# First stage of a four-stage transformer kernel: PSUM banks, the operand of a difference and the engine of a shift changed

**Profile.** How to read it: one execution, slowest core, us unless ns; L and a number is a source line. 1 busy time by engine, 2 the same in 40 slices (tenths; PEclk the granted TensorE clock), 3 DMA queues, 4 the chain that set the end, 5 groups by cost and what they waited for, 6 DMA issues and landing times. The chain is left out here.

```text
span 1296.7 us, 16118 instructions
## 1 busy us (share of the span) xinstructions
PE 1108.9 (86%) x5200; PEld 655.8 (51%) x5200; DVE 913.4 (70%) x1933; ACT 658.2 (51%) x1204; POOL 261.1 (20%) x294
## 2 busy tenths in 40 slices
PE   4798888885999999786888888888979968999996
PEld 1222233322666667443455555555556636766774
DVE  2778888884878777675857677675775627787775
ACT  1233333443654555388356565665655646555553
POOL 1444444451000000030122122111212220000000
PEclk9888888886899999888688898998999988999999
DMA  5000000000242322246967568675756302312321
GB/s 189 0 1 1 0 0 0 1 1 1 66 131 66 98 99 66 37 142 169 307 166 203 133 175 204 166 199 136 204 136 148 76 27 105 130 67 81 117 66 65
DMA packets 45502, 129.04 MB, mean 100 GB/s; under 512 B 6512, under 2 KB 8560, under 8 KB 38768
## 3 DMA queue, kind: packets, MB, share of 16 engines
q1 hardware_dynamic: 43376, 127.53, 34.8%
q10 hardware_dynamic: 2048, 0.53, 0.2%
HBM read 88.72 MB, written 36.70 MB: 97 GB/s over the span
## 5 line engine op out<-in xcount | busy, mean ns | idle before, releaser
L1457 DVE TENSOR_REDUCE attn_maxima<-attn_ps_p 128x1 f32<-128x512 f32 (+3 forms) x235 | 146.0, 637 | 101.9 <-PE attn_ps_p L965 87.0
L1834 ACT ACTIVATE moe_hidden<-moe_ps_h 128x512 f32<-128x512 f32 x128 | 76.4, 597 | 147.3 <-PE moe_ps_y L1772 145.7
L1376 POOL TENSOR_SCALAR_AFFINE_SELECT attn_probs<-attn_probs 128x512 f32<-128x512 f32 x128 | 85.1, 700 | 319.0 <-ACT attn_probs L1209 319.0
L960 PE MATMUL attn_ps_p<-attn_stack 96*128 96x384 f32 (+3 forms) x341 | 121.3, 399 | 9.9 <-DVE attn_maxima L1457 9.0
L1956 DVE TENSOR_TENSOR moe_gated<-moe_ps_y,moe_gate_all 128x512 f32<-128x512 f32 x106 | 73.1, 690 | 75.6 <-issue 46.8
L1008 PE MATMUL attn_ps_q<-attn_stack 128*128 128x128 f32 (+3 forms) x343 | 109.7, 384 | 11.3 <-DMA attn_stack<-attn_neg_max 8.6
L1754 PE MATMUL moe_ps_h<-moe_x_high,moe_w_high 128*128 128x512 f32 x256 | 107.5, 420 | 0.0
L1457 DVE TENSOR_REDUCE attn_maxima<-attn_ps_t 128x1 f32<-128x384 f32 (+3 forms) x117 | 74.4, 636 | 45.6 <-PE attn_ps_t L965 43.6
L585 POOL TENSOR_TENSOR rwkv_rs<-rwkv_recept,rwkv_state 128x512 f32<-128x512 f32 x64 | 76.3, 1193 | 136.2 <-DVE rwkv_state L664 132.7
L1756 PE MATMUL moe_ps_h<-moe_x_high,moe_w_low 128*128 128x512 f32 x256 | 103.1, 403 | 0.0
L1755 PE MATMUL moe_ps_h<-moe_x_low,moe_w_high 128*128 128x512 f32 x256 | 102.8, 402 | 0.0
(11 more groups left out here) (256 smaller groups left out, 2452.0 us busy)
## 6 DMA issues: line engine op xcount, KB each, us to landing
moe_gate_all<-moe_gates SPq DMA_DIRECT2D x128, 256.0 KB, 4.9
attn_kept<-attn_parts SPq DMA_DIRECT2D x16, 1536.0 KB, 7.9
attn_stack<-attn_kept SPq DMA_DIRECT2D x64, 384.0 KB
attn_stack<-attn_kept SPq DMA_DIRECT2D x64, 192.0 KB
attn_value<-attn_values SPq DMA_DIRECT2D x5, 1792.0 KB, 12.0
attn_values<-attn_early SPq DMA_DIRECT2D x2, 1792.0 KB, 5.6
attn_values<-attn_probs SPq DMA_DIRECT2D x2, 1792.0 KB, 21.6
experts_in_w<-in_w SPq DMA_DIRECT2D x2, 1024.0 KB, 11.2
```

What stands on the lines that cost most here:

```text
L960: return mm(tiles(m)[:, i, :], stack[0][q][0:ROWS, h + i, t * P:(t + 1) * P], stack[1][q][0:ROWS, h + i, 0:(t + 1) * P], **flags)
L1376: nc.gpsimd.affine_select(out=tile, in_=tile, compare_op=ALU.is_ge, fill=0.0, base=0, pattern=[[0, 4], [1, P]], channel_multiplier=-1).the ...
L1457: nc.vector.tensor_reduce(maxima[:, u % 2, h:h + heads, t], tiles, AX_X, ALU.max).then_inc(g_free, 1)
```

**Old kernel.**

| | before |
|---|---|
| time, median of 3 runs | 1296.38 us (1288.96 to 1299.49) |
| time of the profiled execution | 1298.49 us |
| its span in the trace | 1296.7 us |
| mean granted TensorE clock | 0.912 |
| TensorE matmul busy | 1108.9 us, 86% |
| VectorE busy | 913.4 us, 70% |
| ScalarE busy | 658.2 us, 51% |
| GpSimd busy | 261.1 us, 20% |

**Reference program.**

```python
x = x + _L0_attn_a_ref(_layernorm(x), ...)   # the first stage, below
x = x + _L0_ffn_ref(_layernorm(x), ...)
x = x + _L0_attn_b_ref(_layernorm(x), ...)
x = x + _L0_ffn_ref(_layernorm(x), ...)

def _L0_attn_a_ref(x, ...):                  # 16 heads of K = 8 channels
    xs = jnp.pad(x, ((0, 0), (1, 0), (0, 0)))[:, :-1]
    xx = xs - x
    xxx = x + xx * time_maa_x
    m = jnp.tanh(xxx @ time_maa_w1).reshape(Bc, Tc, 5, TM_DIM)
    m = jnp.einsum('btfe,fec->fbtc', m, time_maa_w2)
    xw = x + xx * (time_maa_w + mw)          # and so xk, xv, xr, xg
    r, k, v = xr @ W_r, xk @ W_k, xv @ W_v
    g = jax.nn.silu(xg @ W_g)
    w = time_decay + jnp.tanh(xw @ time_decay_w1) @ time_decay_w2
    y = _wkv6(r, k, v, w, time_faaaa)        # S = S * exp(-exp(w)) + k v, read out by r
    yn = groupnorm(y) * ln_gamma + ln_beta
    return yn * g @ W_o
```

**Change tried.** It gives the spread values two PSUM banks, and TensorE makes the spread of slot n + 1 at the head of slot n instead of at its end. The turned rows are written to the second product bank, so that the number of banks stays the same; the turn waits for the last reader of that bank. The difference xx takes the unshifted operand from PSUM instead of from the copy in SBUF (it still waits for the copy). VectorE's mean is made with the negative sign, and GpSimd multiplies it by rstd right after it made rstd; VectorE's operation for the shift is gone.

```diff
--- before.py
+++ after.py
@@ -193,7 +193,7 @@
         self.statistics(v, b)
         self.scale(v, b, wait_free)
 
-    def statistics(self, v, b, batch=None):
+    def statistics(self, v, b, batch=None, negative=False):
         nc, step, batch = self.nc, Steps(v, self.order, b, 3), b if batch is None else batch
         for t in range(TC):
             last = nc.vector.bn_stats(self.stats[:, t, :], self.x[:, bass.ds(batch * T + t * P, P)])
@@ -202,7 +202,7 @@
         even, odd = self.stats[:, :, 0:3], self.stats[:, :, 3:6]
         nc.vector.tensor_tensor(self.sums[:], even, odd, ALU.add)
         step(nc.vector.tensor_tensor(self.gap[:], even[:, :, 1], odd[:, :, 1], ALU.subtract))
-        nc.vector.tensor_scalar(self.mean[:], self.sums[:, :, 1], 0.5, None, ALU.mult)
+        nc.vector.tensor_scalar(self.mean[:], self.sums[:, :, 1], -0.5 if negative else 0.5, None, ALU.mult)
         nc.vector.scalar_tensor_tensor(self.gap_square[:], self.gap[:], 0.25, self.gap[:], ALU.mult, ALU.mult)
         step(nc.vector.tensor_scalar(self.inner[:], self.sums[:, :, 2], 1.0 / C, LN_EPS, ALU.mult, ALU.add))
         nc.vector.tensor_tensor(self.var_eps[:], self.inner[:], self.gap_square[:],
@@ -286,9 +286,11 @@
         inv_std = sb("inv_std", [P, T])
         z = sb("z", [P, T])
 
-        ps_t, ps_v, ps_y, ps_s = ps("ps_t"), ps("ps_v"), ps("ps_y"), ps("ps_s")
+        ps_v = [ps("ps_v0"), ps("ps_v1")]
+        ps_y, ps_s = ps("ps_y"), ps("ps_s")
         ps_m = [ps("ps_m0"), ps("ps_m1")]
         ps_p = [ps("ps_p0"), ps("ps_p1")]
+        ps_t = ps_p[1]
 
         prepared = sem("prepared")
         turned = sem("turned")
@@ -327,8 +329,10 @@
             loads.wait(pe)
             pe.wait_ge(prepared, 1)
 
-            def turn(b):
+            def turn(b, first):
                 pe.wait_ge(norm.normed, b + 1)
+                if not first:
+                    pe.wait_ge(dve_free, b * BY_DVE)
                 for t in range(TC):
                     last = nc.tensor.transpose(ps_t[:, t * P:(t + 1) * P], norm.xn[:, t * P:(t + 1) * P], ident[:])
                 last.then_inc(turned, 1)
@@ -338,8 +342,6 @@
                 out = ps_p[n % 2]
                 if n == 0 and not first:
                     pe.wait_ge(act_free, b * BY_ACT)
-                if n == 1 and not first:
-                    pe.wait_ge(dve_free, b * BY_DVE)
                 if 2 <= n <= 6:
                     pe.wait_ge(act_free, b * BY_ACT + n - 1)
                 if n >= 7:
@@ -384,12 +386,12 @@
                 j = ORDER[n]
                 if n == 0:
                     pe.wait_ge(dve_free, b * BY_DVE + 1)
-                if not (first and n == 0):
-                    pe.wait_ge(kv_ready, b * J + n)
+                if not (first and n < 2):
+                    pe.wait_ge(kv_ready, b * J + n - 1)
                 rows = slice(0, HALF) if j < 4 else slice(HALF, P)
                 takes = spread[rows, (j % 4) * P:(j % 4 + 1) * P]
-                mm(ps_v[:], takes, v_high[rows, s, :], start=True, stop=False)
-                mm(ps_v[:], takes, v_low[rows, s, :], start=False, stop=True).then_inc(vj_done, 1)
+                mm(ps_v[n % 2][:], takes, v_high[rows, s, :], start=True, stop=False)
+                mm(ps_v[n % 2][:], takes, v_low[rows, s, :], start=False, stop=True).then_inc(vj_done, 1)
 
             def sum_k(b, half, first):
                 pe.wait_ge(rs_ready, b * J + 4 * half + 4)
@@ -428,7 +430,7 @@
 
             def front(b, s, slot, first=False):
                 if slot == 0:
-                    turn(b)
+                    turn(b, first)
                 if slot == 1:
                     mixing(b, s, first)
                 if 2 <= slot < 7:
@@ -454,14 +456,14 @@
             def chunk(b, s, first=False, late=False, last=False):
                 spread_v(b, s, 0, first)
                 for n in range(J):
+                    if n + 1 < J:
+                        spread_v(b, s, n + 1, first)
                     if not last:
                         front(b + 1, 1 - s, n)
                     if not first:
                         tail(b - 1, n)
                     if n == 6:
                         sum_k(b, 0, first)
-                    if n + 1 < J:
-                        spread_v(b, s, n + 1, first)
 
             for slot in range(J):
                 front(0, 0, slot, first=True)
@@ -591,6 +593,8 @@
                         front(b + 1, 1 - s, n)
                     if n == 5 and not (late or last):
                         norm.on_pool(pool, b + 2)
+                        pool.wait_ge(norm.rstd_ready, b + 3)
+                        tt(shift[:], norm.mean[:], norm.rstd[:], ALU.mult).then_inc(shift_ready, 1)
 
             norm.on_pool(pool, 0)
             norm.on_pool(pool, 1)
@@ -618,7 +622,7 @@
                 p = lambda n: ps_p[n % 2]
                 if slot == 0:
                     v.wait_ge(xT_ready, b + 1)
-                    tt(xx[:], xT[:, 0:T], xT[:, 1:T + 1], ALU.subtract).then_inc(xx_ready, 1)
+                    tt(xx[:], xT[:, 0:T], ps_t[:], ALU.subtract).then_inc(xx_ready, 1)
                     v.wait_ge(xx_ready, b * 2 + 1)
                     stt(xxx[:], xx[:], col[:, MAA_X:MAA_X + 1], xT[:, 1:T + 1], ALU.mult, ALU.add).then_inc(xx_ready, 1)
                 if 2 <= slot < 7:
@@ -655,7 +659,7 @@
                 if n == 0:
                     v.wait_ge(act_free, (b + 1) * BY_ACT)
                     v.wait_ge(decay_order, b + 1)
-                tt(kv[:, n % 2, :], key[:, s, :], ps_v[:], ALU.mult).then_inc(kv_ready, 1)
+                tt(kv[:, n % 2, :], key[:, s, :], ps_v[n % 2][:], ALU.mult).then_inc(kv_ready, 1)
 
             def scan(b, s, n, first):
                 v.wait_ge(kv_ready, b * J + n + 1)
@@ -680,10 +684,7 @@
                     if not first and n >= 2:
                         tail(b - 1, 1 - s, n)
                     if n == 4 and not (late or last):
-                        norm.statistics(v, b + 2)
-                    if n == 6 and not (late or last):
-                        v.wait_ge(norm.rstd_ready, b + 3)
-                        stt(shift[:], norm.mean[:], -1.0, norm.rstd[:], ALU.mult, ALU.mult).then_inc(shift_ready, 1)
+                        norm.statistics(v, b + 2, negative=True)
 
             norm.on_vector(v, 1, (turned, 1))
             for slot in range(J):
```

**Outcome.** New time over old: 0.9871, so faster.

| | before | after |
|---|---|---|
| time, median of 4 runs each | 1293.45 us (1288.96 to 1299.49) | 1277.39 us (1276.33 to 1284.17) |
| ratio, with 95% interval | | 0.9871 [0.9829, 0.9913] |
| span of the profiled execution | 1296.7 us | 1276.6 us |
| mean granted TensorE clock | 0.912 | 0.923 |
| TensorE matmul busy | 1108.9 us, 86% | 1093.0 us, 86% |

The account below looks back on a forecast made before the run. VectorE and TensorE were taken to pace each other in the first stage, about 34.3 us per batch. 1.7 + 0.6 - 0.7 = 1.6 us per batch, times 8, about 12.8 us off, gave 1284 us, range 1270 to 1295 us.

Parts of the forecast that it names:

- VectorE and TensorE pace each other: First stage: each engine waits for the other in a batch of about 34.3 us; neither could go below about 29 us.
- VectorE's wait for the spread becomes in part a wait for the term: Before the product with the key: spread wait of 4.3 us per batch goes, partly replaced by waiting for the same slot's term.
- 1.7 us per batch from the place: First stage, spread matmuls one slot ahead on TensorE: VectorE's waits shrink by an estimated 1.7 us per batch.
- 0.9 us was to come off a wait of 3 us: Slot 2: term ended at 153.06 us, its reader began at 154.00 us, so about 0.9 us of VectorE's wait goes.
- over the slots: The step from slot 2 to all slots of a batch, estimated at 1.7 us per batch.
- 0.6 us per batch from the difference: VectorE's xx reading PSUM, on the chain to the mixing: falls from 1295 ns to about 684 ns, 0.6 us saved.
- 0.7 us per batch given back by the shift on GpSimd: Shift moved behind GpSimd's rstd, ahead of the batch's last xf: delays the next batch by an estimated 0.7 us.
- The other side: Shift costs GpSimd 1.94 us and more, TensorE's clock falls below 0.91: 0.7 us longer per batch, 1302 us; slower, chance 0.07.
- all three terms: Per batch in the first stage: 1.7 us gained by the place, 0.6 by the difference, 0.7 lost to the shift.

**Why the prediction was right.**

The main cause is the place of the spread matmuls on TensorE, one slot ahead. With that place and the banks it needs, but none of the rest of the change, the kernel took 1280.0 us, against 1295.7 us for the kernel before, timed beside it. With everything of the change but the spreads put back to the end of the slot, it took 1292.3 us. The whole change took 1277.4 us, beside 1293.5 us for the kernel before; where kernels were not timed together, their ratios to the kernel before are compared below. VectorE's idle time before the product with the key fell from 15.1 us in 120 us to nothing, and all its idle time from 19.5 to 9.6 us.

1. *VectorE and TensorE pace each other, and VectorE's wait for the spread becomes in part a wait for the term, the mixing product that TensorE makes in the same slot.* So it was: of the 15.1 us, 3.0 us came back as a wait for the terms. The forecast did not have the other wait that came, 4.2 us for the gate, where 0.7 us had stood.

2. *1.7 us per batch from the place, worked out from slot 2, where 0.9 us was to come off a wait of 3 us.* The slot was read well. Its wait fell from 3.03 us (for the spread) to 1.94 us (for the term) with the place alone, both with the matmuls ahead of it at a low clock, and from 1.38 to 0.29 us between the changed kernel with the old place and with the new, both at the full clock: 1.09 us each time. The size of the sum was right as well. The place alone gave 15.7 us, 2.0 us for each of 8 batches; undone alone, it cost about 12 us by the ratios, 1.5 us per batch; and with one more matmul per batch in both kernels, which brought both to a stage clock of 0.90, it was worth 11.4 us, 1.4 us per batch. But "over the slots" was an estimate, and part of its hitting is luck: slot 7 was not looked at. Its spread stood behind a product that waits for GpSimd and behind the sums over the state, and VectorE got it 8.1 us after the last term began, with the new place after 6.1 us (the clock differs between these two rows).

3. *0.6 us per batch from the difference.* The operation fell from 1295 to 679 ns. Alone, in the kernel before, that gave 3.4 us, a ratio of 0.9974 [0.9948, 1.0000], 0.4 us per batch; added to the place, it gave 6.1 us (1280.0 to 1273.8 us, with intervals that overlap a little), 0.8 us per batch. The forecast lies between.

4. *0.7 us per batch given back by the shift on GpSimd, and nothing credited for taking it off VectorE.* With the shift left on VectorE the kernel took 1273.8 us, so the move cost 3.6 us by the medians and 7.5 us by the ratios, 0.4 to 0.9 us per batch. The ratios' intervals, [0.9783, 0.9843] and [0.9829, 0.9913], overlap, so neither the size nor that the move cost anything is settled; nothing shows a gain. The reason was sound in part. The shift itself took only 0.20 us on GpSimd, and of the 1.05 us that VectorE was spared about 0.6 us per batch came back as a longer wait for the gate, which hangs on GpSimd's last xf.

5. *The other side: a slow shift and a clock that falls because TensorE is denser.* Neither came. The shift took 0.20 us, and the clock over the stage was 0.88 after and 0.84 before; in none of the other kernels timed was it below 0.85.

In sum 12.8 us were forecast and 16.7 us measured, with an interval of 11 to 22 us. The signs of all three terms held, or are not contradicted. By the kernels that were timed together, the place gave 15.7 us where 13.6 were forecast, the difference 6.1 us where 4.8 were, and the shift took back 3.6 to 7.5 us where 5.6 were. The shortfall is mostly the place's term, within the noise of these runs.

The forecast had no term for a higher clock, and the place does not need one: at the same mean clock of 0.916 the kernel before took 1292 to 1297 us, and the kernel with the place alone 1278.8 us (one run). Yet executions of one kernel are shorter where their clock is higher (1281 to 1282 us at 0.92 and 1270 to 1271 us at 0.93 for one of them). Over all runs an estimate from their clocks and times gives about 8 us for 0.01. The four runs after the change had 0.919 on average, sixteen runs of the kernel before 0.913, which by that estimate goes with some 5 of the 16.7 us. This is a correlation; one more matmul per batch at the old place, which raised the stage's clock from 0.85 to 0.90, gained 4.6 us, with an interval that overlaps that of the kernel without it. So the clock's share remains open.

**What to carry to other kernels.**

When an engine with a fixed order makes small tiles for another, look at what stands ahead of the tile in that order, and above all at what there waits for a third engine. Moving the producer ahead costs a second buffer, but the gain comes from the place: with a second buffer at the old place, the kernel was hardly faster than with the shorter difference alone (1292.3 and 1292.6 us). An operation taken off an engine that then waits for something else gains little, however long it was: of 1.05 us spared, 0.6 us became a wait here, and the kernel was not faster. Look for the wait that takes its place before you pay for it elsewhere.

**What the runs showed of the hardware.**

**The clock.** In the kernel with the old place TensorE waited 1.89 us for GpSimd, after other short waits, and the granted clock then was at half for about 10 us of the batch, long after the wait. The products of that stretch took 2.07 us for two matmuls, at the full clock 1.12 us. With one matmul more in that wait, of 1.12 us, the clock of the same stretch was 0.99 instead of 0.53. Although it is additional work, the kernel did not get slower for it (1292.3 us without and 1287.7 us with, ratios 0.9963 and 0.9926 to the kernel before); nor did the stage end earlier in the trace (306.8 and 306.4 us).

**VectorE behind GpSimd.** The timeline of the kernel before has two operations of VectorE with all operands in SBUF that take far longer than their size, beside operations of GpSimd:

```profile
137.13 1.54 POOL L579 TENSOR_TENSOR rwkv_xf<-rwkv_mixed,rwkv_xT 128x512 f32<-128x512 f32 x1
137.64 1.05 DVE L686 SCALAR_TENSOR_TENSOR rwkv_shift<-rwkv_mean,rwkv_rstd 128x4 f32<-128x4 f32 x1
...
144.00 1.28 POOL L585 TENSOR_TENSOR rwkv_rs<-rwkv_recept,rwkv_state 128x512 f32<-128x512 f32 x1 [2.06 <-DVE rwkv_state L664]
...
144.32 1.51 DVE L621 TENSOR_TENSOR rwkv_xx<-rwkv_xT 128x512 f32<-128x512 f32 x1
```

The shift has 4 elements per partition and ends at 138.69 us, where GpSimd's operation ends (138.67 us). The difference ends 0.55 us after GpSimd's (145.83 and 145.28 us). In another batch of the same kernel no operation of GpSimd stood beside the same difference, with the same operands, and it took less than half the time:

```profile
76.71 0.69 DVE L621 TENSOR_TENSOR rwkv_xx<-rwkv_xT 128x512 f32<-128x512 f32 x1
```

In the kernel after the change one operand is in PSUM, and beside GpSimd the difference takes no longer than that:

```profile
140.07 1.29 POOL L587 TENSOR_TENSOR rwkv_rs<-rwkv_recept,rwkv_state 128x512 f32<-128x512 f32 x1 [2.91 <-DVE rwkv_state L668]
...
140.44 0.68 DVE L625 TENSOR_TENSOR rwkv_xx<-rwkv_xT,rwkv_ps_p 128x512 f32<-128x512 f32 x1
```

The Trainium skill, in "SBUF — State Buffer", section "Who interferes with whom", says that a VectorE instruction with two SBUF inputs contends with a GpSimd instruction that reads SBUF, since its second input comes through a read interface that the two share. These rows agree with it: 1.51 us beside GpSimd with both operands in SBUF, 0.69 us without GpSimd beside it, and 0.68 us beside GpSimd with one operand in PSUM.
